# A four-model graph network: edge-score products on the DVE, and five buffers for the low-bit broadcasts

### What is the reference?

```python
def _mpnn(x, edge_index, edge_attr, mlp_w, mlp_b, ew1, ew2, bn_g, bn_b):
    n = x.shape[0]
    row, col = (edge_index[0], edge_index[1])
    deg = jax.ops.segment_sum(jnp.ones((edge_index.shape[1],), x.dtype), col, num_segments=n)
    dinv = jnp.where(deg > 0, deg ** (-0.5), 0.0)
    norm = dinv[row] * dinv[col]
    h = x
    for l in range(N_LAYERS):
        edge_fea = jnp.concatenate([edge_attr[:, 3:] @ ew1[l], edge_attr[:, 0:3] @ ew2[l]], axis=-1)
        msg = norm[:, None] * (h[row] + edge_fea)
        agg = jax.ops.segment_sum(msg, col, num_segments=n)
        h = jax.nn.relu(jnp.concatenate([h, agg], axis=1) @ mlp_w[l] + mlp_b[l])
        mu = h.mean(axis=0)
        var = h.var(axis=0)
        h = (h - mu) * jax.lax.rsqrt(var + BN_EPS) * bn_g[l] + bn_b[l]
        if l != N_LAYERS - 1:
            h = jax.nn.relu(h)
    return h
...
x = _layernorm(x + _L0_gnn_ref(x, edge_index, edge_attr_4, ...), axis=-1)
x = _layernorm(x + _L1_gnn_ref(x, edge_index, L1_gnn_W, L1_gnn_b), axis=-1)
x = _layernorm(x + _L2_gnn_ref(x, edge_index, L2_gnn_W1, ...), axis=-1)
x = _layernorm(x + _L3_gnn_ref(x, edge_index, L3_gnn_W, L3_gnn_b), axis=-1)
```

### Which lines change?

The product of masked norms and attributes moves from POOL to the DVE, into `es_sum` ahead of the sum. POOL keeps the gathers, which now wait for the mask and the product alone. `es_sum(0)` comes directly after `es_mask(0)`. The broadcasts of the lookup get five buffers for two (in memory that is free by then), and a transfer waits for the one two before it where it waited for the one before; two semaphores take turns. Broadcasts 2 to 4 are issued ahead of the lookup, once the stores of keys and degrees have landed.

```diff
+BCAST = 5
...
-        slo_bc = [cut(adj32, 16800 + 2048 * i, 2048, f16) for i in range(2)]
+        slo_bc = [cut(adj32, at, 2048, f16) for at in (16800, 18848, 14752, 12704, 10656)]
...
-                for q in range(CH):
-                    pool.wait_ge(aw_in[q % 2], 16 * (q // 2 + 1))
-                    pool.wait_ge(md_ready, q + 1)
-                    if q:
-                        pool.wait_ge(esw_ready, q)
-                    v = aw[q % 2][0:PA, :].rearrange("p (e k) -> p k e", k=4).unsqueeze(2).broadcast_to((PA, 4, WD, P))
-                    G.tensor_tensor(prod[0:PA, :, :, :], md[0:PA, :, :].unsqueeze(1).broadcast_to((PA, 4, WD, P)), v,
-                                    ALU.mult).then_inc(prod_ready, 1)
-                    if q + 2 < CH:
-                        pool.wait_ge(prod_ready, q + 1)
-                        window_dinv(q + 2)
-                        window_att(q + 2)
+                for q in range(2, CH):
+                    pool.wait_ge(md_ready, q - 1)
+                    window_dinv(q)
+                    pool.wait_ge(prod_ready, q - 1)
+                    window_att(q)
...
                 def broadcast_low(j):
+                    if j >= BCAST:
+                        sp.wait_ge(sel_ready, 2 * (j - BCAST + 1))
                     if j >= 2:
-                        sp.wait_ge(sel_ready, 2 * (j - 1))
-                    sp.dma_start(slo_bc[j % 2], flat(slo_row, j * P * PIECE, [[0, P], [1, P * PIECE]])).then_inc(sel_in, 16)
-                    if j + 1 < PIECES:
-                        sp.wait_ge(sel_in, 16 * (j + 1))
+                        sp.wait_ge(sel_in[j % 2], 16 * (j // 2))
+                    sp.dma_start(slo_bc[j % BCAST], flat(slo_row, j * P * PIECE, [[0, P], [1, P * PIECE]])).then_inc(sel_in[j % 2], 16)
...
                 load_w(1, 0, 0)
+                sp.wait_ge(key_stored, 48)
+                sp.wait_ge(deg_stored, 16)
                 for j in range(2, PIECES):
                     broadcast_low(j)
-                sp.wait_ge(att_parts, 32)
+                    if j == BCAST:
+                        sp.wait_ge(att_parts, 32)
+                for j in (PIECES - 2, PIECES - 1):
+                    sp.wait_ge(sel_in[j % 2], 16 * (j // 2 + 1))
...
                 def onehots(j):
 
-                    dve.wait_ge(sel_in, 16 * (j + 1))
-                    V.tensor_scalar(slo_bc[j % 2], slo_bc[j % 2], pidx[:, 0:1], None, ALU.is_equal).then_inc(onehot_ready, 1)
+                    dve.wait_ge(sel_in[j % 2], 16 * (j // 2 + 1))
+                    V.tensor_scalar(slo_bc[j % BCAST], slo_bc[j % BCAST], pidx[:, 0:1], None, ALU.is_equal).then_inc(onehot_ready, 1)
...
                 def es_mask(q):
 
                     dve.wait_ge(dw_in[q % 2], 16 * (q // 2 + 1))
-                    if q:
-                        dve.wait_ge(prod_ready, q)
...
                 def es_sum(q):
+                    dve.wait_ge(aw_in[q % 2], 16 * (q // 2 + 1))
+                    dve.wait_ge(md_ready, q + 1)
+                    v = aw[q % 2][0:PA, :].rearrange("p (e k) -> p k e", k=4).unsqueeze(2).broadcast_to((PA, 4, WD, P))
+                    V.tensor_tensor(prod[0:PA, :, :, :], md[0:PA, :, :].unsqueeze(1).broadcast_to((PA, 4, WD, P)), v,
+                                    ALU.mult).then_inc(prod_ready, 1)
                     dve.wait_ge(prod_ready, q + 1)
...
                 ring(1, 3)
+                ring(1, 4)
                 es_mask(0)
-                ring(1, 4)
+                es_sum(0)
                 ring(1, 5)
-                es_sum(0)
                 es_mask(1)
...
-                    low_t = slo_bc[j % 2].rearrange("q (p e) -> q p e", e=PIECE)
+                    low_t = slo_bc[j % BCAST].rearrange("q (p e) -> q p e", e=PIECE)
```

More of the change, by code:

```diff
@@ L276, in build @@
         dinv = Dinv("all")
-        (ring_ready, win_done, win_kept, sel_in, onehot_ready, sel_ready, sel_used, dnv_ready, dnv_stored, md_ready,
+        (ring_ready, win_done, win_kept, onehot_ready, sel_ready, sel_used, dnv_ready, dnv_stored, md_ready,
          prod_ready, esw_ready, esw_stored, es_in, es_hi, es_lo, lut_step) = sems(
-             "ring_ready win_done win_kept sel_in onehot_ready sel_ready sel_used dnv_ready dnv_stored md_ready "
+             "ring_ready win_done win_kept onehot_ready sel_ready sel_used dnv_ready dnv_stored md_ready "
              "prod_ready esw_ready esw_stored es_in es_hi es_lo lut_step")
@@ L283, in build @@
         aw_in = sems("aw_in0 aw_in1")
+        sel_in = sems("sel_in0 sel_in1")
         dw_in = sems("dw_in0 dw_in1")
```

### What does the profiler show before the change?

How to read it: one execution, slowest core, us unless ns; L and a number is a source line. 1 busy time by engine, 2 the same in 40 slices (tenths; PEclk the granted TensorE clock), 3 DMA queues, 4 the chain that set the end, 5 groups by cost and what they waited for, 6 DMA issues and landing times.

```text
span 1775.5 us, 23593 instructions
## 1 busy us (share of the span) xinstructions
PE 1613.2 (91%) x10003; PEld 954.5 (54%) x10003; DVE 852.9 (48%) x1650; ACT 412.4 (23%) x874; POOL 119.2 (7%) x116
## 2 busy tenths in 40 slices
PE   4777887998999599989998999779999999999997
PEld 3666655765555365546554555435555555555553
DVE  7876898655677741144114411473332223434332
ACT  2500333444200230033003300362221111222111
POOL 1000554000000000000000000000001111000000
PEclk8855998998999799989999999899999999999999
DMA  7544053345243324332433235745333344476610
GB/s 171 219 164 176 17 175 104 131 150 187 68 139 130 130 71 136 130 130 72 135 130 130 95 130 130 163 110 130 130 130 130 131 142 144 136 143 137 153 40 23
DMA packets 351335, 225.98 MB, mean 127 GB/s; under 512 B 174898, under 2 KB 347597, under 8 KB 349430
## 3 DMA queue, kind: packets, MB, share of 16 engines
q1 hardware_dynamic: 350214, 221.98, 41.4%
q0 software_dynamic: 1008, 2.41, 0.5%
HBM read 150.08 MB, written 34.16 MB: 104 GB/s over the span
## 4 chain that ended last, share of the span: by engine, by line
PE 82%; DVE 10%; ACT 3%; DMA 2%; issue 2%; POOL 0%; DVEq 0%; SPq 0%; ACTq 0%
PE ps L1529 64%; PE ps L1546 5%; PE ps L1513 4%; PE ps L1809 4%; PE ps L1676 4%; DMA adj<-slo_row 2%; PE ps L1689 2%; DVE adj L1204 1%; DVE adj L1205 1%; DVE dop L981 1%; ACT adj L869 1%; DVE adj L988 1%; ACT adj L879 1%; DVE adj L1043 0%; DVE work L939 0%
## 5 line engine op out<-in xcount | busy, mean ns | idle before, releaser
L1529 PE MATMUL ps<-adj,work 128*128 128x448 f16 x4900 | 976.1, 355 | 7.7 <-DVE work L939 4.7
L1529 PEld LDWEIGHTS ps<-adj,work 128*128 128x128 f16 x4900 | 481.3, 99 | 428.1 <-issue 10.7
L1529 PE MATMUL ps<-adj 128*128 128x448 f16 x1400 | 267.5, 352 | 0.0
L988 DVE TENSOR_TENSOR adj<-ps,adj 128x448 f32<-128x448 f32 x70 | 43.5, 621 | 372.0 <-PE ps L1529 371.9
L1529 PEld LDWEIGHTS ps<-adj 128*128 128x128 f16 x1400 | 136.8, 98 | 126.0 <-issue 0.4
L729 ACT ACTIVATE adj<-adj,fcol 128x448 f32<-128x448 f32 x70 | 46.3, 667 | 522.0 <-DVE adj L991 521.9
L939 DVE SCALAR_TENSOR_TENSOR work<-ps,work 128x448 f16<-128x448 f32 (+3 forms) x75 | 43.1, 613 | 244.8 <-ACT work L914 241.2
L794 ACT ACTIVATE adj<-ps 128x400 f16<-128x400 f32 x196 | 93.1, 501 | 211.7 <-PE ps L1676 211.7
L1513 PE MATMUL ps<-adj,work 128*128 128x256 f16 (+1 forms) x750 | 101.3, 291 | 35.6 <-DVE work L977 35.6
L1676 PE MATMUL ps<-adj 128*128 128x100 f16 x784 | 99.5, 274 | 23.4 <-DVE adj L1205 14.9
L1676 PEld LDWEIGHTS ps<-adj 128*128 128x128 f16 x784 | 85.3, 148 | 49.0 <-DVE adj L1205 18.1
(11 more groups left out here) (160 smaller groups left out, 1051.9 us busy)
## 6 DMA issues: line engine op xcount, KB each, us to landing
adj<-adj_dram SPq DMA_DIRECT2D x42, 2800.0 KB, 10.3
adj_dram<-adj SPq DMA_DIRECT2D x7, 2800.0 KB, 11.0
adj<-slo_row SPq DMA_DIRECT2D x13, 1024.0 KB, 4.7
att_table<-adj SPq DMA_DIRECT2D x2, 3328.0 KB, 14.4
adj<-in_x SPq DMA_DIRECT2D x8, 640.0 KB, 8.9
adj<-in_L_gnn_mlp_w SPq DMA_DIRECT2D x10, 256.0 KB, 8.6
key_table<-adj SPq DMA_DIRECT2D x1, 1664.0 KB
dnv_table<-adj SPq DMA_DIRECT2D x1, 1664.0 KB
```

The source lines that it names most:

```text
L988: V.tensor_tensor(raw[:, h, at], acc[g % 2][h], bc[:, at], ALU.mult).then_inc(acc_read, 1)
L1529: last = T.matmul(acc[g % 2][h], part[:, a, b, h * P:(h + 1) * P], slot(g)[:, b, :], start=(b == 0 and a == 0), stop=ends)
```

### How long did it take before?

| what | before |
|---|---|
| median of 3 runs | 1779.28 us |
| the profiled execution's own time / its span | 1777.59 us / 1775.5 us |
| mean granted TensorE clock | 0.945 |
| busy: PE, DVE, ACT, POOL | 1613.2, 852.9, 412.4, 119.2 us |
| lookup, 88 to 167 us: PE, DVE busy, granted clock | 54.02, 57.33 us of 79, 0.51 |
| chunks 1 to 3, 167 to 200 us | PE 29.31, DVE 23.94 us of 33, clock 0.88 |
| 200 to 240 us | PE 33.43, DVE 38.46 us of 40, clock 0.96 |
| 240 to 303 us | PE 49.78, DVE 57.16 us of 63, clock 0.91 |
| 303 to 330 us | PE 27.00, DVE 15.03 us of 27, clock 0.97 |
| L1204 with no POOL product beside it (timeline) | 1.2 us |
| broadcast `adj<-slo_row` x13 | 1024 KB, median 4.7 us from issue to landing |

### What happened to the run time?

Run time went down by 1.1%.

The changed kernel takes 1759.88 us (median of 4 runs, 1759.63 to 1761.43) against 1779.51 us before (1778.0 to 1780.76): ratio 0.9892, 95% interval 0.988 to 0.9904. That is 19.6 us faster. It is also 15.9 us slower than the forecast 1744 us, and above its range of 1735 to 1757 us.

A forecast was written before the change was run, and what follows sets the result against it. Early DVE work and broadcast waits bound it; from about 303 us matmuls of L1529 carry the chain, so early gains reach the end. Lookup minus 15.5 us and windows minus 19 us, about 35 us: 1744 us, range 1735 to 1757.

The forecast's parts named there:

- the lookup would be DVE-bound at 4.75 us a piece and win 15.5 us: Lookup of the norms (88 to 167 us): five buffers remove 15.9 us of broadcast waits, leaving 13 DVE-bound pieces; minus 15.5 us.
- a product on POOL stretches the DVE instruction beside it: Edge scores and windows (167 to 303 us): each POOL product stretches a DVE instruction about 4.8 us, seven times, 33.6 us.
- the product has the 2048 elements of the sum, so some 2.2 us each, 15.5 us in all: Edge scores and windows: a DVE product priced from the sum of 2.27 us with as many elements per partition.
- its way to a slower kernel: Stride-four products over 10 us each, 70 us against 33.6 removed, broadcasts winning nothing: some 1800 us; slower by over 0.2%: 0.02.
- most of that returns: Edge scores and windows: 18 us less DVE busy time and TensorE's waits mostly come back; minus 19 us, 14 to 27 possible.
- TensorE's one wait for an eviction: Edge scores and windows: TensorE waited 6.9 us for an eviction behind a stretched DVE instruction, counted among what mostly returns.

### Why the forecast had the direction and missed the size

The main cause of the 19.6 us gained: the DVE no longer waits for a broadcast in the lookup of the norms. It waited 15.9 us in six pieces before and never after; a piece takes 4.7 us on average where it was 6.0 us, and the lookup ends 16.7 us earlier. With the new broadcasts alone (five buffers, two transfers under way, early issue) and the products left on POOL, the kernel took 1762.5 us against 1781.3 us (ratio 0.9901, 0.9883 to 0.9918). The main cause of the miss: the product on the DVE takes 3.94 us, not the 2.2 us assumed, because it reads the attributes four float32 apart. With them side by side it took 2.28 us and the kernel 1747.1 us.

Point by point:

- That the lookup would be DVE-bound at 4.75 us a piece and win 15.5 us was right, a little low: 4.62 us from piece to piece, and 16.7 us. Thirteen pieces of 4.75 us in place of the 78.6 us of before would be 16.8 us by themselves. The transfers themselves got no faster (median 4.9 us from issue to landing for 4.7 us); they are early, since several stand ready. One of them took 23.6 us to land (5.8 us at most before), and the stores of the attribute table 21.2 us in the median (14.4 us before). Nobody waited longer for either.
- That a product on POOL stretches the DVE instruction beside it was right: L1204's mean fell from 1594 to 1222 ns when the product left POOL, and no instruction of 5 to 6 us is left in its line. The Trainium skill, in the page SBUF — State Buffer, section "Who interferes with whom", has a DVE instruction with two SBUF inputs contend with a GpSimd instruction that reads SBUF, and one of them block. The trace agrees: a ring's one-hot of 1.2 us, which compares two tiles in SBUF, took 6.01 us beside the first product, and the products, 5.65 us at the first, took up to 9.46 us when they met the DVE. The last of the seven stretched instructions has one tile as its input: it took 5.74 us where 0.39 us is usual. All seven together were stretched by some 34.4 us, forecast 33.6 us.
- The failed step was the term of the sum "the product has the 2048 elements of the sum, so some 2.2 us each, 15.5 us in all". It was 3.94 us each, 27.6 us in all, 12.1 us more. The forecast saw the stride and used it only for its way to a slower kernel, at over 10 us a product; it gave the likely case no share of it. Seven products of other forms in one kernel settle what costs: with strided attributes 4.01 and 3.96 us where the masked norms are repeated and 3.96 us where a full tile stands in for them, and with the attributes side by side 2.27 and 2.28 us. The Trainium skill, page SBUF — State Buffer, section "Door 1: The DMA port swizzle", says that each access which crosses to a new line of 16 bytes pays; a step of four float32 is 16 bytes. The measurements agree that such a step costs (1.73 times the time). The same note has a stride of up to four float32 free; there the measurement differs, and it decides.
- How much DVE time is worth in the windows stage was the next step ("most of that returns"). For the size of the product it held about one for one: products of half the size (2.04 us) in six chunks made the kernel 11.3 us faster for 11.3 us of DVE time, and none at all 23.7 us for 23.6 us; the stage itself got 11.4 and 22.9 us shorter. For the trade of stretching against products it held less well: with the products moved and the broadcasts left as before, 6.8 us less DVE time gave about 3 us (ratio 0.9983, 0.9974 to 0.9993). In the profile of the changed kernel the stage is only 0.6 us shorter than before, with TensorE idle 20.5 us for 23.5 us and its matmuls 2.3 us longer at a clock of 0.88 for 0.92. Beside the new broadcasts alone the stage was 136.8 us, 2.1 us longer than before, so there the moved products took 2.7 us off it. The product and sum of one chunk and the mask of the next, about 7 us, now stand in one block in which no ring is made. That would explain the loss, and the longest ring wait (4.79 us, 3.06 before) points to it. No other order was tried, so it stays argued.
- The forecast counted on TensorE's one wait for an eviction (6.9 us), held up behind a stretched DVE instruction. The stretching went and the wait stayed, at 6.5 us: ScalarE waits there for a DVE instruction, and the product of 3.96 us now stands ahead of that one. The wait was 4.5 us with the product at 2.28 us, and gone without the product.
- The rest of the sum: with the product at 2.28 us the kernel took 1747.1 us, 3 us above the forecast 1744 us and inside its range. The stage was then 14.9 us shorter than before for 18.4 us less DVE time, where 19 us were forecast for 18 us. So the 15.9 us missed are some 12.8 us of stride and 3 us left over: the stage gave 4 us less than forecast and the lookup 1 us more. That the time then fell inside the range doesn't make the forecast of the stage exact.

### What carries over to other kernels?

Before work is moved to the engine that sets the pace, take its price from an instruction with the same strides, not only the same count: here 2048 float32 products cost 2.28 us side by side and 3.94 us with one operand four elements apart. What a neighbour's contention costs is the stretch of what stands beside it (4.9 us a time here), and it has to be set against the full price of the moved work: here 34.4 us went and 27.6 us came. And where a transfer's landing and the work on it alternate, having the next transfers issued early helped here although none got faster.

### What did the runs show of the hardware?

- A DVE product of two float32 operands in SBUF, 112x2048: 2.28 us with both side by side, 3.96 us with one of them at a step of 16 bytes. Beside the strided operand, repeating the other one cost nothing (3.96 and 4.01 us for 3.96 us with a full tile).
- A one-operand pass over as many elements: 1.22 us side by side, 2.09 us at the step of 16 bytes.
- TensorE's waits and its matmul time went together between two of these kernels: with the attributes side by side the windows stage had 7.8 us less waiting (20.5 to 12.8 us) and 6.5 us less matmul time, at a granted clock of 0.96 for 0.88, between its two levels of 1.2 and 2.4 GHz. Soon after a gap, groups of four matmuls took 1.5 to 1.7 us where four in a steady run take 0.94 us. It is no fixed rate: from before to after the change the waits fell by 3.0 us and the matmuls took 2.3 us more, at 0.88 for 0.92.
- POOL's instruction that issues an indirect transfer took longer too beside a busy DVE: after the change six took 2.54 to 8.46 us, where it takes 0.93 us with the DVE idle or in a sum (L1242). Five of the six ended 0.8 us after a DVE instruction with two tiles as inputs had ended (the longest at 254.94 us, behind the product that ended at 254.13 us). Nobody waited for them. What holds them is not shown further.
